# QR columns, t2, v and squaring in another order on TensorE, and the low parts of h1 on VectorE in place of GpSimd

## The edit

On TensorE the product of column 6 moves from behind the second spread to just behind the last scores, and that of column 7 to between the first two products of qk of the next sample; t2 moves ahead of v, and fc1 tile 0 waits for five low parts of qk, not six. ScalarE and VectorE take their parts of columns 6, 7 and 0 in the new order. The low parts of h1 are made on VectorE by `h1_low`, which was there for the first sample. On VectorE the low parts of h2 come before the last low part of qk, and v_out and the first squaring come after two maxima. GpSimd makes the bias of x2 ahead of its last low part of g.

```diff
--- before.py
+++ after.py
@@ -630,14 +630,13 @@
                 if not last_attention:
                     t1(n + 1)
                 scores(n, 7)
+
+                pe.wait_ge(S["prob_out"], n * 8 + 7)
+                qr(n, 6, 2)
                 spread(n, 0)
                 sums(n, 1)
                 pv(n, 2)
                 spread(n, 1)
-                if not last_attention:
-
-                    pe.wait_ge(S["h32_1"], (n + 2) * KB)
-                qr(n, 6, 1)
                 sums(n, 2)
                 pv(n, 3)
                 spread(n, 2)
@@ -647,33 +646,35 @@
             def step(i, last_attention):
 
                 n = i + 1
+
+                row_used(i, 7)
                 qk(n, 0)
+                qr(i, 7, 5)
                 spread(i, 3)
                 qk(n, 1)
-
-                pe.wait_ge(S["nrm_out"], n * HG)
-                qr(i, 7, 7)
-
-                row_used(i, 7)
                 proj(i)
                 qk(n, 2)
+
+                row_used(i, 8)
                 qk(n, 3)
                 qr(n, 0, 7)
                 qk(n, 4)
                 qk(n, 5)
+                pe.wait_ge(S["qk_lo_out"], n * 6 + 4)
+                t2(i)
 
                 pe.wait_ge(S["x2_out"], (i + 1) * NT)
                 v(n)
-                pe.wait_ge(S["qk_lo_out"], n * 6 + 4)
-                t2(i)
                 square(i * PER_SAMPLE_SQ)
 
                 pe.wait_ge(S["h32_2"], (i + 1) * KB)
                 max_scores(n, 0)
                 max_scores(n, 1)
 
+                pe.wait_ge(S["qk_lo_out"], n * 6 + 5)
+                fc1(i, 0)
+
                 pe.wait_ge(S["qk_lo_out"], n * 6 + 6)
-                fc1(i, 0)
                 for j in range(1, FT):
                     fc1(i, j)
                     if j < FT - 1:
@@ -850,10 +851,10 @@
                 o_copy(n, 1)
                 exp(n, 6)
                 exp(n, 7)
+                pivot_row(n, 6, 2)
                 if not last_attention:
                     h1(n + 1)
                 o_copy(n, 2)
-                pivot_row(n, 6, 1)
                 o_copy(n, 3)
 
             def gelu(n, following):
@@ -871,9 +872,9 @@
 
             def step(i, last_attention):
                 n = i + 1
-                qk(n, range(2))
-                pivot_row(i, 7, 7)
-                qk(n, range(2, 4))
+                qk(n, range(1))
+                pivot_row(i, 7, 5)
+                qk(n, range(1, 4))
                 pivot_row(n, 0, 7)
                 qk(n, range(4, 6))
                 h2(i)
@@ -987,26 +988,12 @@
                     pool.wait_ge(S["gated2"], n * NT + tt + 1)
                     pool.tensor_tensor(xb[:, tt, :], xb[:, tt, :], gated[:, tt, :], ALU.add).then_inc(S["x3_out"], 1)
 
-            def h1_low(n):
-                for kb in range(FB):
-                    pool.wait_ge(S["hhi1"], n * KB + kb + 1)
-                    pool.tensor_tensor(h1_lo[:, kb, :], h32[:, kb, :], h1_hi[:, kb, :].bitcast(f32),
-                                       ALU.subtract).then_inc(S["h1_out"], 1)
-                pool.wait_ge(S["hhi1"], (n + 1) * KB)
-                pool.wait_ge(S["h1_out"], n * KB + FB)
-                low = slice(2 * REM, 4 * REM)
-                pool.tensor_tensor(h1_hi[low, FB, :], h32[low, FB, :], h1_hi[low, FB, :].bitcast(f32),
-                                   ALU.subtract).then_inc(S["h1_out"], 1)
-                pool.wait_ge(S["h1_out"], (n + 1) * KB)
-
             def attention(n, last_attention, finish=lambda: None):
                 if not last_attention:
                     rstd_of(0, n + 1, S["mv1"], S["eps1"], S["rstd1"])
                 reflector(n, 4)
                 reflector(n, 5)
                 finish()
-                if not last_attention:
-                    h1_low(n + 1)
                 reflector(n, 6)
 
             def step(i, last_attention):
@@ -1015,8 +1002,9 @@
                 rstd_of(1, i, S["mv2"], S["eps2"], S["rstd2"])
                 keep_flags(i * PER_SAMPLE_SQ)
                 reflector(n, 0)
-                x2_bias(i)
                 for j in range(FT):
+                    if j == FT - 1:
+                        x2_bias(i)
                     g_low(i, j)
                     if j in (1, 5):
                         keep_flags(i * PER_SAMPLE_SQ + (j + 3) // 4)
@@ -1317,37 +1305,40 @@
                 inverse(n, 0)
                 qr_row(n, 5)
                 normalize(n, 0)
+                qr_sign(n, 6)
                 if not last_attention:
                     h1(n + 1)
                 inverse(n, 1)
                 normalize(n, 1)
-                qr_sign(n, 6)
+                if not last_attention:
+                    h1_low(n + 1)
+                qr_row(n, 6)
                 inverse(n, 2)
                 normalize(n, 2)
-                qr_row(n, 6)
                 inverse(n, 3)
 
             def step(i, last_attention):
                 n = i + 1
+                qk_low(n, 0)
+                qr_sign(i, 7)
                 normalize(i, 3)
-                qk_low(n, 0)
                 qk_low(n, 1)
-                qr_sign(i, 7)
                 qr_row(i, 7)
                 x2(i)
                 qk_low(n, 2)
                 qk_low(n, 3)
                 norm_apply(i, 1, xb, S["rstd2"], S["xn2"])
+                qk_low(n, 4)
                 qr_sign(n, 0)
-                qk_low(n, 4)
                 h2(i)
+                h2_low(i)
                 qk_low(n, 5)
-                h2_low(i)
-                v_out(n)
-                square(i * PER_SAMPLE_SQ)
                 for h in range(H):
                     row_max(n, h)
                     if h == 1:
+                        v_out(n)
+                        square(i * PER_SAMPLE_SQ)
+                    if h == 3:
                         qr_row(n, 0)
                     if h in (5, 9, 13):
                         qr_sign(n, h // 4)
```

## The program it belongs to

```python
ada = silu(t_emb) @ w_ada + b_ada            # shift, scale, gate for both halves
x = x + gate_a * attn(modulate(ln(x), shift_a, scale_a))
h = modulate(ln(x), shift_f, scale_f)
x = x + gate_f * (gelu(h @ w_fc1 + b_fc1) @ w_fc2 + b_fc2)
...
U, _ = qr(P)                                 # P is 288 x 64
R = expm(A)                                  # one skew 64 x 64 matrix A per sample
z = x @ U
x_rot = x + (z @ R - z) @ U.T
```

## The kernel as it stood

| | us |
|---|---|
| median of 3 runs (lowest to highest) | 646.28 (639.64 to 652.61) |
| profiled execution | 643.16 |
| its span | 640.5 |
| busy: TensorE, its weight loads | 559.7, 469.4 |
| busy: VectorE, ScalarE, GpSimd | 396.6, 236.8, 207.9 |

### Profiler output for the unedited kernel

One profiled execution on the slowest core, in us unless ns is written; L12 is line 12 of the kernel. 1 busy time (PEld: TensorE's weight loads), 2 busy tenths in 40 slices (PEclk: granted clock), 3 DMA queues, 4 the chain that ended last, 5 costly groups with the idle time before them and its releaser, 6 DMA issues.

```text
span 640.5 us, 15091 instructions
## 1 busy us (share of the span) xinstructions
PE 559.7 (87%) x5064; PEld 469.4 (73%) x5064; DVE 396.6 (62%) x1173; ACT 236.8 (37%) x454; POOL 207.9 (32%) x569
## 2 busy tenths in 40 slices
PE   5887979979997899799979997999799989958997
PEld 5526867769777888688769776977698779847754
DVE  2546762676558855785587558755876588454353
ACT  2421025232624462336233623363436343604221
POOL 1000212243334533443344334433444344322200
PEclk9998556987998999899988999899989999997999
DMA  8943300230034012301230024003400330140012
GB/s 245 335 140 102 90 3 2 75 94 2 31 84 111 0 41 80 102 0 34 84 105 0 29 84 111 0 20 92 110 1 3 102 102 1 41 148 1 1 45 103
DMA packets 34270, 44.06 MB, mean 69 GB/s; under 512 B 4866, under 2 KB 27250, under 8 KB 33858
## 3 DMA queue, kind: packets, MB, share of 16 engines
q1 hardware_dynamic: 34082, 43.61, 23.2%
q10 hardware_dynamic: 160, 0.08, 0.0%
HBM read 19.98 MB, written 4.52 MB: 38 GB/s over the span
## 4 chain that ended last, share of the span: by engine, by line
PE 51%; DVE 22%; issue 11%; DMA 6%; POOL 4%; SPq 2%; DVEq 1%; ACT 1%; POOLq 1%
PE bank L327 48%; DVE Pc L1134 4%; DVE rowmax L1258 3%; DMA q_st<-nm_lo 2%; DVE h L1209 2%; PE bank L475 2%; DMA gates<-in_b_gate 2%; DVE av L1130 1%; DMA wskew<-in_w_skew 1%; DVE w_j L1128 1%; DVE xb L1288 1%; DVE gated L1286 1%; DVE h_lo L1236 1%; POOL rstd L939 1%; PE bank L466 1%
## 5 line engine op out<-in xcount | busy, mean ns | idle before, releaser
L1258 DVE TENSOR_REDUCE rowmax<-bank 128x2 f32<-128x512 f32 x128 | 85.8, 689 | 29.1 <-PE bank L327 28.0
L954 POOL TENSOR_TENSOR qs<-SR,power 96x1 f32<-96x1 f32 x64 | 35.0, 547 | 153.4 <-ACT SR L820 152.7
L975 POOL TENSOR_TENSOR g_lo<-g,g_hi 128x256 fp32r<-128x256 f32 x72 | 52.5, 729 | 90.1 <-ACT g_hi L868 89.5
L327 PE MATMUL bank<-k_st,q_st 72*128 72x256 f32 x256 | 64.4, 347 | 18.8 <-DVE rowmax L1258 9.4
L327 PE MATMUL bank<-h_hi,wfc_hi 128*128 128x256 f32 x216 | 65.2, 307 | 10.2 <-DVE h_hi L1240 10.2
L865 ACT ACTIVATE g<-bank,bfc 128x256 f32<-128x256 f32 x72 | 34.1, 473 | 104.3 <-PE bank L327 104.3
L831 ACT ACTIVATE probs<-bank 128x1024 f32<-128x1024 f32 x64 | 63.0, 1021 | 13.3 <-PE bank L327 12.7
L327 PEld LDWEIGHTS bank<-k_st,q_st 72*128 72x128 f32 x256 | 46.5, 228 | 26.3 <-DVE rowmax L1258 14.8
L327 PE MATMUL bank<-Pc,a_j 96*96 96x64 f32 x512 | 60.7, 268 | 5.1 <-DVE a_j L1141 3.5
L327 PEld LDWEIGHTS bank<-Pc,a_j 96*96 96x96 f32 x512 | 56.9, 183 | 9.5 <-DVE a_j L1141 5.2
L327 PEld LDWEIGHTS bank<-h_hi,wfc_hi 128*128 128x128 f32 x216 | 45.2, 212 | 11.8 <-issue 9.6
(11 more groups left out here) (190 smaller groups left out, 1242.8 us busy)
## 6 DMA issues: line engine op xcount, KB each, us to landing
wskew<-in_w_skew SPq DMA_DIRECT2D x10, 288.0 KB, 3.6
q_st<-qk_hi SPq DMA_DIRECT2D x32, 90.0 KB
q_st<-qk_lo SPq DMA_DIRECT2D x32, 90.0 KB
k_st<-qk_hi SPq DMA_DIRECT2D x32, 90.0 KB
k_st<-qk_lo SPq DMA_DIRECT2D x32, 90.0 KB
xa<-in_x SPq DMA_DIRECT2D x8, 288.0 KB, 2.9
xb<-in_x SPq DMA_DIRECT2D x8, 288.0 KB, 3.0
gate_bc<-gate_scratch SPq DMA_DIRECT2D x8, 288.0 KB, 3.6
```

The lines of the kernel that those rows point to most:

```text
L327: return pe.matmul(out, lhsT, rhs, start=start, stop=stop)
L954: glink(n, k, 1, pool.tensor_tensor(root_j, SR[:, j], power[0:KP, 0:1], ALU.pow))
L975: pool.tensor_tensor(g_lo[:, j, :], g32[:, j % NG, :], g_hi[:, j, :].bitcast(f32), ALU.subtract).then_inc(S["glo_out"], 1)
L1258: dve.tensor_reduce(rowmax[:, :, h], bank[:, 4 + h % 2, :].rearrange("p (t m) -> p t m", t=NT), AX.X, ALU.max).then_inc(S["max_out"], 1)
```

## On the chip

Run time went up by 4.3%.

| | before | after |
|---|---|---|
| median (us) | 647.14 | 673.52 |
| lowest to highest (us) | 639.64 to 652.61 | 670.44 to 680.77 |
| span of the profiled execution (us) | 640.5 | 678.9 |
| TensorE busy, the rest of the span (us) | 559.7, 80.8 | 583.1, 95.8 |
| mean granted clock of TensorE | 0.917 | 0.879 |

The kernel became slower, by a ratio of 1.0432 with a 95% interval of 1.0306 to 1.0558.

What follows compares the result with a forecast made beforehand. TensorE was taken to set the pace, so only its waits counted: +2.3 - 1.0 = +1.3 us a step, +9 for seven steps, less a little for the early column 7, about +5 us: 651 us, range 634 to 667.

Steps and rivals of the forecast that it cites:

- the sum: Over the seven middle steps: 2.3 us lost less 1.0 us won, +1.3 us a step, about +5 us in all.
- The third inverse: End of attention, VectorE: inverse 3.2 us later, TensorE itself 0.9 us later, so 2.3 us a step lost.
- the 1.62 estimated: Low parts of h1 on VectorE ahead of the third inverse: 1.62 us, read from the same operations on h2.
- The gain: TensorE's waits for h2's low parts and h, 2.2 us a step, go; 1.0 us stays won after column 0's later update.
- The clock: Around fc1 tile 0: filled stretch may keep full clock, 2 to 3 us a step back, about 635 us.
- a second dip: The new wait of TensorE may add another fall of the granted clock, taking the time towards 665 us.

## Afterwards

### Why the prediction was wrong

The forecast was 651 us in a range of 634 to 667 us, most likely within 2%; measured were 673.52 us, 4.3% more than before.

- **The main cause was left out of the sum.** The diff also moves GpSimd's bias of x2 from the start of fc1 to its end, and the prediction gave that no term and no reason for leaving it out. There it runs beside VectorE's update of QR column 3. In the trace the three operations of that update on Pc took 2.37 us in place of 0.68, and the step before them 0.78 in place of 0.21; they stand ahead of the last row maximum, for which TensorE waits. That wait grew from 0.95 to 3.2 us a step, 7.2 to 23.0 us in all, the largest growth of any wait. With this one call moved and all else as before, the kernel took 662.86 us against 644.25, a ratio of 1.0364 (1.0196 to 1.0531); with it put back in the kernel after, the time fell from 673.52 to 653.82 us, a ratio of 1.0254 (1.0054 to 1.0454).
- **The third inverse was the second cause, and its mechanism was named rightly.** The prediction said that the low parts of h1 and the update of column 6 on VectorE would hold up the spread of group 2, 2.3 us a step. The wait measured was 1.70 us. With the inverse ahead of the update alone it was 0.20 us, and the time 654.85 us, a ratio of 1.0260 (1.0104 to 1.0416). So the update (1.55 us) was the cost. The low parts of h1 took 1.17 us and not the 1.62 estimated, and nearly all of that hid behind TensorE's own work: the row that the estimate was read from, 1.20 us for two operations, had been taken beside GpSimd's bias of x2, and that same slowing was the cost that the sum left out. Taken out of the kernel after, each of the two causes gives back about as much time as the other; that the bias is the larger rests on the waits, for the intervals of the times overlap.
- **The gain was rightly cut, and even what was left did not show.** Of the 2.2 us a step that TensorE had waited ahead of fc1 and its maxima, the prediction counted 1.0 us as won, since the update for the next QR pivot now stands later. The waits for the low parts of h2, for h and for a maximum at the start of fc1 fell by 21.8 us (10.2 + 5.5 + 9.4 to 1.8 + 1.5), but the waits for the next QR pivot grew from 3.5 to 18.0. With the bias put back early and the third inverse ahead of the update of column 6 the kernel took 643.41 us, ratio 1.0017 (0.9956 to 1.0078), and still waited 17.0 us for pivots. With the update for that pivot put first, TensorE waited 20.6 us for the maxima instead, and the time stayed at 645.95 us. At the start of fc1 VectorE as a whole is late; what is taken from the waits ahead of fc1 is waited for there.
- **The clock, named as what might carry the time to 665 us, carried a part of the loss.** The forecast had it as a side risk, "a second dip". In the kernel after, the granted clock fell to 0.50 behind the 3.2 us wait for the maxima, for 3.4 us. With the bias alone moved, TensorE's idle time grew by 11.1 us and its busy time, for the same work, by 10.8 us, at a granted clock of 0.907 in place of 0.917. So here a microsecond of wait was worth about two in the time. It is no general price: with the bias put back in the kernel after and the third inverse still late, idle time was 8.9 us above that of before and busy time 0.6 us, at 0.918.

### What to carry to other kernels

Go through a diff engine by engine and give every moved call a term in the sum, those on the engine that is mostly idle too: ask what it will run beside at its new place, and whether the two engines slow each other there. An operation put ahead of another on an in-order engine costs its length less what the waiting engine has to do meanwhile; small pieces that others wait for, such as an inverse of 0.2 us, belong ahead of long ones. Where a wait is filled but the engine behind it has no time to spare, look for the next operation that waits for the same engine before counting the gain.

### What the runs showed of the hardware

VectorE was held up for the length of a GpSimd operation, not in proportion: in the kernel after, its step of 0.21 us took 0.78 us beside a GpSimd operation of 0.80 us that had begun 0.05 us earlier, and ended 0.03 us after it. GpSimd's two operations of the bias took 0.80 and 1.40 us there (0.79 and 1.41 before). The Trainium skill says so on the page SBUF — State Buffer, section Who interferes with whom: the two share a port pair that is locked for a whole instruction, a VectorE instruction with two SBUF inputs contends with a GpSimd instruction that reads SBUF, and the order of issue decides who blocks. The update of Pc, with two inputs in SBUF, agrees: the first of its three operations took 1.50 us beside the GpSimd operation of 1.40 us. The step of 0.21 us has one tensor and one scalar per partition as inputs; the sentence on two inputs does not speak of it; that it was held is what the trace shows. On who blocks, the recorded starts are too close to tell: that first operation on Pc begins 0.02 us ahead of GpSimd's and was the one held. With the bias put back to its earlier place in the kernel after, both engines were held in turn:

```profile
262.05 0.76 DVE L1223 TENSOR_TENSOR h_lo<-h,h_hi 128x256 fp32r<-128x256 f32 x2
262.09 1.98 POOL L971 TENSOR_TENSOR xb<-xb,gb 128x576 f32<-128x576 f32 x1
262.83 1.52 DVE L1227 TENSOR_TENSOR h_hi<-h,h_hi 64x256 fp32r<-64x256 f32 x1
```

There GpSimd's operation of 1.40 us took 1.98, and VectorE's next one, of 0.42 us, took 1.52.

Before the change the same bias ran beside the low parts of h2, and these took 1.20 us for two where they took 0.75 us after it. The bias in the trace of before, then the same low parts in the traces of before and after:

```profile
260.41 1.41 POOL L970 TENSOR_TENSOR xb<-xb,gb 128x576 f32<-128x576 f32 x1
261.23 1.20 DVE L1236 TENSOR_TENSOR h_lo<-h,h_hi 128x256 fp32r<-128x256 f32 x2
...
269.81 0.75 DVE L1224 TENSOR_TENSOR h_lo<-h,h_hi 128x256 fp32r<-128x256 f32 x2
```

There it cost less: with the one call moved and all else as before, TensorE's wait for these low parts fell only from 10.2 to 6.9 us, while that for the last maxima grew from 7.2 to 23.1.

The granted clock also fell to half behind a shorter wait: in the kernel after, in a window of 4 us TensorE was busy for 1.90 us (it waited 1.92 us for a pivot), and the mean of the next 4 us was 0.64. Behind the same wait in another step of the same trace it stayed full, as the last line shows:

```profile
274.00:278.00 4.00, 1.90 (x16) 1.49 (x15) 3.79 (x12) 1.31 (x3) 2.22 (x4) 1.00 0.40 110
278.00:282.00 4.00, 4.00 (x48) 3.66 (x47) 2.74 (x9) 1.16 (x3) 2.09 (x7) 0.64 0.31 93
...
211.80:219.80 8.00, 7.61 (x87) 7.20 (x87) 6.42 (x17) 2.32 (x6) 3.36 (x9) 1.00 0.19 57
```
